# A four-layer graph network on one core: setup spread over the first element, lone pass restacked, orders within a step moved

### What does this kernel compute?

```python
x = _layernorm(x + _L0_gnn_ref(x, adj, Wq, Wk, Wv))        # rel = adj.T * (q k^T), rows divided by their norm, times v
x = _layernorm(x + _L1_gnn_ref(x, adj, weight, bias))      # D^-1/2 adj D^-1/2 (x W) + b
x = _layernorm(x + _L2_gnn_ref(x, adj, adj, w3, u3, w4, w5, u5, ...))  # gated update, 3 steps
x = _layernorm(x + _L3_gnn_ref(x, adj, Wq, Wk, Wv, Wo, ...))           # 8 heads, masked softmax
# one step of L2:
a = adj @ h; av = concat([a, a])
z = sigmoid(av @ w3.T + h @ u3.T + b); r = sigmoid(av @ w4.T + h @ u3.T + b)
hv = tanh(av @ w5.T + (r * h) @ u5.T + b); h = (1 - z) * h + z * hv
# in L0 the norm of a row needs the sum over 512 columns of rel squared
```

### What was edited?

The loads of the first layer's two weights and of x come first, that of the adjacency later. The first matmul of element 0 needs only the first layer's product of weights; the transposes and splits of adjacency, degrees, gate weights and other weights stand at places within pass 0, in the programs of all engines. GpSimd adds the two tiles of summed squares to one, and TensorE sums that one over columns with four matmuls in place of eight. The lone pass has slots 2 and 3 in a region of its own (LONE), its loads of them wait for other things, and the output product and the last sums come one or two chunks later. In each pass the halves of the first Gram tiles, the mask-and-maximum of two chunks in step 0, a copy in the step end, and the split of the next x stand at other places.

```diff
--- before.py
+++ after.py
+        LONE = rview(0, 2, N)
...
-            sp.dma_start(adj_n[:, :, :], rows(adj)).then_inc(adj_in, 16)
-            for dst, src in ((stk0, wk0), (stq0, wq0), (stv0, wv0)):
+            for dst, src in ((stk0, wk0), (stq0, wq0)):
                 sp.dma_start(dst, rows(src)).then_inc(w0_in, 16)
             sp.dma_start(XT, xtv[0]).then_inc(xt_in, 16)
+            sp.dma_start(stv0, rows(wv0)).then_inc(wv0_in, 16)
+            sp.dma_start(adj_n[:, :, :], rows(adj)).then_inc(adj_in, 16)
+            sp.dma_start(XIN, xv[0]).then_inc(x_in, 16)
...
-                        if n == 2:
+                        if n == 2 and i is None:
+                            sp.wait_ge(a_ps, t * 6 + 6)
+                        elif n == 2:
                             sp.wait_ge(qk_ps, t * 4 + 4)
...
-                            sp.dma_start(f32(STK[c * HD:(c + 1) * HD, slot, :, :]),
+                            sp.dma_start(f32(stacked(slot, i is None)[c * HD:(c + 1) * HD]),
...
+                gp.wait_ge(sq_s, i * 3 + 2)
+                nc.gpsimd.tensor_tensor(REL[:, 0], REL[:, 0], REL[:, 2], ALU.add).then_inc(sq_s, 1)
...
+                    if i == 0:
+                        gp.wait_ge(s_dve, deg + 1)
+                        nc.gpsimd.tensor_tensor(dtmp[:, 2, :], dtmp[:, 1, :], mhalf[:, 0:NT],
+                                                ALU.pow).then_inc(s_pool, 1)
+                        gp.wait_ge(s_act, w1_h + 1)
+                        nc.gpsimd.tensor_tensor(W["w1"][:, L], st1, f32(W["w1"][:, H]), ALU.subtract).then_inc(s_pool, 1)
...
-                        if k == 13 and i is not None:
+                        if k == 11 and i is not None:
                             xT_lo(i + 1)
                 elif i is not None:
+                    other_weights()
                     xT_lo(i + 1)
...
+                if i == 0:
+                    adjacency(0)
+                    adjacency(1)
...
+                        if j == STEPS - 1:
+                            act.wait_ge(u3_ps, i + 1)
+                            xT_hi(i + 1)
...
+                    if i is not None and j < STEPS - 1:
+                        h_hi(0)
...
+            dve.wait_ge(xT_h, 1)
+            TT(HTS[:, L], XT, f32(HTS[:, H]), ALU.subtract).then_inc(xT_l, 1)
+            for name, bank, at in (("g0", G0_BANK, g0_h), ("wv0", WV0_BANK, wv0_h)):
+                dve.wait_ge(s_act, at + 1)
+                TT(W[name][:, L], ps[:, bank, :].rearrange("p (a b) -> p a b", a=DT), f32(W[name][:, H]),
+                   ALU.subtract).then_inc(s_dve, 1)
...
+            def degrees_and_sums():
+                prep(nc.vector.reduce_sum(dtmp[:, 0, :], adj_n[:, :, :], AX.X))
+                settled()
+                TS(dtmp[:, 1, :], dtmp[:, 0, :], 1.2e-38, None, ALU.max).then_inc(s_dve, 1)
+                dve.wait_ge(w2_in, 16 * 5)
+                prep(TT(st4[:, :, 0:D], st4[:, :, 0:D], st4[:, :, D:2 * D], ALU.add))
+                prep(TT(st3[:, :, 0:D], st3[:, :, 0:D], st3[:, :, D:2 * D], ALU.add))
+                settled()
+                dve.sem_inc(s_dve, 1)
+                TT(st3[:, :, 0:D], st3[:, :, 0:D], st4[:, :, 0:D], ALU.subtract).then_inc(s_dve, 1)
+                TT(st5[:, :, 0:D], st5[:, :, 0:D], st5[:, :, D:2 * D], ALU.add).then_inc(s_dve, 1)
+                TS(stu5, stu5, 0.5, None, ALU.mult).then_inc(s_dve, 1)
...
+            def gate_weights():
+                for k, name in enumerate(VIA_PSUM):
+                    dve.wait_ge(s_act, wt_h + k + 1)
+                    STT(W[name][:, L], ps[:, WT_BANK[k], :].rearrange("p (a b) -> p a b", a=DT),
+                        0.5 if name in HALVED else 1.0, f32(W[name][:, H]), ALU.mult, ALU.subtract).then_inc(s_dve, 1)
...
                     if t is not None:
-                        if j == 0:
-                            masked(B_)
-                        masked(C)
+                        masked(B_ if j == 0 else C)
                     if i is not None:
                         for d in range(DT):
                             dve.wait_ge(z_t, m + (d + 1))
                             mark("g", STT(hT[:, d], tz[:, d], -1.0, hT[:, d], ALU.add, ALU.mult))
-                    if t is not None and j > 0:
-                        masked(E)
+                    if t is not None:
+                        masked(C if j == 0 else E)
                     if i is not None:
...
+            pe.wait_ge(w0_in, 16 * 2)
+            for d in range(DT):
+                for e in range(DT):
+                    ins = mm(ps[:, G0_BANK, d * D:(d + 1) * D], stq0[:, e, d * P:(d + 1) * P], stk0[:, e, :],
+                             start=e == 0, stop=e == DT - 1)
+            ins.then_inc(s_pe, 1)
...
                     gram(0, (0,))
+                    gram(1, (0,))
                 if o is not None:
                     back(o, 15, 0)
                 if i is not None:
                     gram(0, (1,))
-                    gram(1).then_inc(s_ps, 1)
+                    gram(1, (1,)).then_inc(s_ps, 1)
...
-                    pe.wait_ge(sq_s, i * 2 + 2)
+                    pe.wait_ge(sq_s, i * 3 + 3)
                     for s in range(NT):
-                        for c in (0, 2):
-                            ins = mm(ps[:, 0, s:s + 1], REL[:, c, s * P:(s + 1) * P], ones1[:, :],
-                                     start=c == 0, stop=c == 2)
+                        ins = mm(ps[:, 0, s:s + 1], REL[:, 0, s * P:(s + 1) * P], ones1[:, :], start=True, stop=True)
                     ins.then_inc(ssq_ps, 1)
...
                     natural_tiles(6, X3T, W["wv"], 0, None)
+                    lone_score(2)
                     natural_tiles(6, X3T, W["wv"], 1, vv_ps)
-                    lone_score(2)
                     lone_score(3)
                     for k in range(CHUNKS):
-                        if k == 13:
+                        if k == CHUNKS - 1:
                             pe.wait_ge(ttr, t * TILES + TILES)
...
+                if first:
+                    pe.wait_ge(s_dve, lo_flag + 1)
+                    mm(ps[0:1, 4, 0:1], inexact[:, 1:2], ones1[:, :], start=True, stop=True).then_inc(s_pe, 1)
+                    gate_weights()
+                    pe.wait_ge(s_dve, flag + 1)
+                    lo_words = pe.value_load(any_lo[0:1, 0:1])
```

More of the change, by code:

```diff
@@ L148, in gnn_stack @@
         NW, ND = len(VIA_PSUM), len(DIRECT)
[L149 to L153, removed]
+        g0_ps, wv0_ps, adjT_ps, flag_ps, wt_ps, crow_ps = 0, 1, 2, 2 + NT, 3 + NT, 3 + NT + NW
+        g0_h, wv0_h, adjT_h, lo_sum, w1_h, wt_h, wd_h = 0, 1, 2, 2 + NT, 3 + NT, 4 + NT, 4 + NT + NW
+        g0_l, wv0_l, adjT_l, deg, w2_sum, lo_flag, flag = 0, 1, 2, 2 + NT, 3 + NT, 7 + NT, 8 + NT
+        wt_l, bv_r, biases = 9 + NT, 9 + NT + NW, 10 + NT + NW
+        consts, deg_r, w1_l, wq_s, wd_l, mask_r = 0, 5, 6, 7, 8, 7 + ND
         W3_LOADS = 4 + 1 + 8 + 2
@@ L206, in lone_bank, with stacked @@
             return 2 if k % 2 == 0 else 4
+        def stacked(slot, alone):
+            return LONE[:, slot - 2] if alone and slot >= 2 else STK[:, slot]
         def qk_bank(k, alone):
@@ L292, in xT_lo, with other_weights @@
                 nc.gpsimd.tensor_tensor(HTS[:, L], XT, f32(HTS[:, H]), ALU.subtract).then_inc(xT_l, 1)
[L294 to L303, removed]
+            def other_weights():
+                nc.gpsimd.tensor_scalar(stq, stq, float(HD) ** -0.5, 1.0, ALU.mult, ALU.mult).then_inc(s_pool, 1)
+                for k, name in enumerate(DIRECT[1:]):
+                    gp.wait_ge(s_act, wd_h + k + 1)
+                    nc.gpsimd.tensor_tensor(W[name][:, L], direct[name], f32(W[name][:, H]),
+                                            ALU.subtract).then_inc(s_pool, 1)
+                gp.wait_ge(s_pool, wd_l + ND - 1)
+                gp.wait_ge(s_pe, crow_ps + 1)
+                nc.gpsimd.tensor_scalar(mask[:, :, :], adj_n[:, :, :], -1.0, NEG, ALU.add, ALU.mult).then_inc(s_pool, 1)
             def split_x(i):
@@ L399, in xT_hi, with adjacency, other_weights @@
                 copy(HTS[:, H], XT).then_inc(xT_h, 1)
-            for s in range(NT):
-                act.wait_ge(s_pe, adjT_ps + s + 1)
[L403 to L416, removed]
+            xT_hi(0)
+            for name, bank, at in (("g0", G0_BANK, g0_ps), ("wv0", WV0_BANK, wv0_ps)):
+                act.wait_ge(s_pe, at + 1)
+                copy(W[name][:, H], ps[:, bank, :].rearrange("p (a b) -> p a b", a=DT)).then_inc(s_act, 1)
+            def adjacency(s):
+                act.wait_ge(s_pe, adjT_ps + s + 1)
+                copy(adjT[:, H, s], ps[:, ADJ_BANK[s], :]).then_inc(s_act, 1)
+            def gate_weights():
+                for k, name in enumerate(VIA_PSUM):
+                    act.wait_ge(s_pe, wt_ps + k + 1)
+                    nc.scalar.activation(W[name][:, H], ps[:, WT_BANK[k], :].rearrange("p (a b) -> p a b", a=DT), ACT.Copy,
```

(144 more changed lines are left out.)

86 lines of the change are left out of this document (19 added, 67 removed).

### What does the profiler show before the change?

The page is one execution under the profiler, slowest core; times in us unless marked ns, Lnnn a source line. Parts: engine busy times, 40 slices in busy tenths (PEclk is TensorE's granted clock), DMA queues, the critical chain, the costliest instruction groups (busy, mean ns, idle before and its releaser), DMA issues.

```text
span 2172.4 us, 34703 instructions
## 1 busy us (share of the span) xinstructions
PE 2058.5 (95%) x12342; PEld 1651.1 (76%) x12342; DVE 1573.2 (72%) x3441; ACT 1251.9 (58%) x2501; POOL 1016.2 (47%) x1138
## 2 busy tenths in 40 slices
PE   6789999999999999999999999999999999999976
PEld 4667787877878777787877878787787877778754
DVE  5566777687777777777777777767777776877756
ACT  3235656566564665646566565656656566564645
POOL 3113545445355554535545354554635454453545
PEclk8899999999999999999999999999999999999989
DMA  4002112030121203022120212212011120311222
GB/s 131 1 20 55 25 49 60 25 73 31 40 50 40 69 20 69 27 53 49 40 69 20 62 27 59 50 36 72 21 45 44 40 69 20 69 40 40 49 49 59
DMA packets 65632, 101.16 MB, mean 47 GB/s; under 512 B 11440, under 2 KB 31152, under 8 KB 65456
## 3 DMA queue, kind: packets, MB, share of 16 engines
q1 hardware_dynamic: 65456, 98.87, 17.9%
HBM read 23.34 MB, written 8.39 MB: 15 GB/s over the span
## 4 chain that ended last, share of the span: by engine, by line
PE 81%; DVE 8%; ACT 5%; issue 3%; POOL 2%; DMA 1%; SPq 1%; DVEq 0%; POOLq 0%; ACTq 0%
PE ps L958 17%; PE ps L960 16%; PE ps L959 16%; PE ps L980 12%; PE ps L1066 8%; PE ps L1050 4%; PE ps L1086 4%; DVE fa L937 1%; DVE fa L936 1%; ACT fa L430 1%; PE ps L1170 1%; PE ps L1353 1%; DVE fa L736 1%; POOL fa L328 1%; DVE fa L930 1%
## 5 line engine op out<-in xcount | busy, mean ns | idle before, releaser
L322 POOL TENSOR_TENSOR rsum<-esum,mhalf 128x2 f32<-128x2 f32 x256 | 211.1, 825 | 623.6 <-ACT fa L430 623.6
L736 DVE CUSTOM_DVE_ANT_0 fa<-ps,mask 128x512 f32<-128x512 f32 x512 | 332.3, 686 | 200.7 <-PE ps L1050 189.7
L328 POOL TENSOR_SCALAR fa<-fa,rsum 128x512 f32<-128x512 f32 x512 | 444.6, 881 | 53.0 <-POOL rsum L322 53.0
L430 ACT ACTIVATE fa<-fa,nmax 128x512 f32<-128x512 f32 x512 | 367.0, 725 | 54.6 <-DVE nmax L736 54.6
L425 ACT COPY pT<-ps 128x512 f32<-128x512 f32 x480 | 279.3, 585 | 194.4 <-PE ps L1066 194.3
L1066 PE MATMUL ps<-ident,fa 128*128 128x128 f32 x1920 | 285.9, 275 | 21.0 <-POOL fa L328 10.8
L1066 PEld LDWEIGHTS ps<-ident,fa 128*128 128x128 f32 x1920 | 227.7, 141 | 100.7 <-issue 26.0
L723 DVE TENSOR_TENSOR ra<-ps,ra 128x512 fp32r<-128x512 f32 x224 | 151.2, 687 | 186.7 <-ACT ra L554 93.5
L980 PE MATMUL ps<-adjT,ra 128*128 128x512 f32 x1024 | 260.6, 404 | 13.5 <-DVE ra L857 8.3
L980 PEld LDWEIGHTS ps<-adjT,ra 128*128 128x128 f32 x1024 | 191.9, 191 | 68.8 <-issue 9.0
L317 POOL TENSOR_TENSOR rstd<-veps,mhalf 128x2 f32<-128x2 f32 x128 | 98.2, 773 | 166.6 <-DVE veps L703 166.6
(11 more groups left out here) (195 smaller groups left out, 4738.8 us busy)
## 6 DMA issues: line engine op xcount, KB each, us to landing
ra<-ra SPq DMA_DIRECT2D x512, 128.0 KB, 2.4
fa<-in_x_T SPq DMA_DIRECT2D x17, 512.0 KB, 4.7
fa<-in_x SPq DMA_DIRECT2D x17, 512.0 KB, 3.9
out<-fa SPq DMA_DIRECT2D x15, 512.0 KB, 3.1
fa<-in_L_gnn_w_w SPq DMA_DIRECT2D x3, 512.0 KB, 8.6
adj_n<-in_adj SPq DMA_DIRECT2D x1, 1024.0 KB, 5.8
fa<-in_L_gnn_u_w SPq DMA_DIRECT2D x2, 256.0 KB, 9.2
out<-xn SPq DMA_DIRECT2D x2, 256.0 KB, 2.1
```

What stands on the lines that cost most here:

```text
L322: nc.gpsimd.tensor_tensor(rsum[:, 2 * k:2 * k + 2], esum[:, 2 * k:2 * k + 2], mhalf[:, 4:6], ALU.pow).then_inc(rs_r, 1)
L328: nc.gpsimd.tensor_scalar(SC[:, g], SC[:, g], rsum[:, 2 * k + u:2 * k + u + 1], 1.0, ALU.mult, ALU.mult).then_inc(nrm, 1)
L430: nc.scalar.activation(SC[:, s % RING], SC[:, s % RING], ACT.Exp, bias=nmax[:, s:s + 1], scale=-1.0, accum_out=esum[:, s:s + 1]).then_inc( ...
L736: nc.vector.tensor_tensor_reduce(out=SC[:, s % RING], in0=ps[:, (4 if i is not None else lone_bank(k)) + u], in1=mask[:, 2 * (k % 8 // 4) ...
```

### What were the times without the change?

| | |
|---|---|
| time, median of 3 runs | 2173.65 us (2171.86 to 2174.0) |
| profiled execution: its own time, span | 2174.16 us, 2172.4 us |
| busy: PE, PE weight loads, DVE, ACT, POOL | 95%, 76%, 72%, 58%, 47% |
| chain that ended last, by engine | PE 81%, DVE 8%, ACT 5%, issue 3%, POOL 2% |
| mean granted TensorE clock | 0.986 of full |

### What was predicted before the run?

TensorE was taken to bound the second to second last pass, a chain of waits pass 0 and the lone pass. Setup 13, squares 13, lone pass 5 and orders 4 sum to 35 us: 2173.65 to about 2138 us, range 2119 to 2155.

### What happened to the run time?

Faster: a run takes 2.5% less time than it did.

The kernel after takes 2118.67 us (median of 4 runs, 2114.17 to 2119.88) against 2172.76 us before; the ratio is 0.9748, with a 95% interval of 0.9731 to 0.9764. That is 54 us less, where 35 were predicted.

The account below looks back on a forecast made before the run.

Parts of the forecast that it names:

- the moves within a pass: Orders within a step, in the steady passes: TensorE has little idle time left, so 4 us over 15 passes.
- the lone pass: At the end: second round of stacking loads earlier, 4 us counted, and moved output product, 1 us; together 5 us.
- the setup: Before element 0 and in pass 0: start 20 us earlier, 7 us given back, net 13 us.
- the column sums: Sums of squares on TensorE: about half of 1.95 us goes, 0.98 us in each of 16 passes; 13 us counted.
- the closing of idle slivers: Second to second last pass: besides removed matmul work, the only way to shorten these TensorE-bound passes; no size of its own.
- 7 us would be given back: Pass 0: moved setup work between dependent steps of element 0 costs 7 of the 20 us.
- GpSimd's third addition: Squares, each pass: one 128x512 addition near 0.88 us, hidden behind the matmuls of U and Q.
- strongest way to the other side: TensorE waits 2 us more for GpSimd in 16 passes; setup and lone-pass gains vanish: near 2185 us; slower 0.03.
- the second round of loads: Lone pass: letting slots 2 and 3 go at once brings these stacking DMAs about 5 us forward, 4 counted.
- the later output product: Lone pass: moving the output product is worth 1 us.

### Why was the prediction wrong?

The direction was right and the time, 2118.67 us, lies just under the range of 2119 to 2155 us that went with the forecast of 2138 us. Of the four terms of the 35 us, the moves within a pass brought 23 us more than was counted and the lone pass some 5 more, the setup 7 and the column sums 4 less; that the sum missed by only 19 us is in part luck.

**Main cause of the 54 us: the moves within a pass.** Made alone in the kernel before, they brought it from 2172.76 to 2144.55 us (ratio 0.9857, 0.9841 to 0.9874) and the distance from pass to pass from 128.60 to 126.78 us, which over 15 passes is 27 us. The prediction had counted 4 us, arguing that TensorE has little idle time left. That is the step that failed. It had itself named the closing of idle slivers as one of two ways to shorten these passes, and that mechanism was right; their price was not. TensorE was 98% busy in a steady pass, but it waited six times in each, and three of these waits went: 0.37 us (a copy of transposed probabilities on ScalarE), 0.32 us (the low part of h from VectorE) and 0.24 us (h itself). These three, 11.4 us in all over 290 to 1900 us, were in the trace of the kernel before, and what stood ahead of their releasers is just what the change moves away. Each was made by order alone: a mask before which VectorE idles 2.41 us for scores stood ahead of the update of h; a 1.04 us copy of the next x stood ahead of the copy of probabilities. With the mask order alone put back the distance grew by 0.64 us, with the copy of x by 0.64 us, with the copy of h and the Gram halves by 0.52 us, and with the first two the wait that belongs to each came back in the list and no other; with the third the wait for the low part of h came back.

**A wait cost more than the idle time beside it.** 0.93 us of booked idle per pass went, and the pass got 1.82 us shorter. In one step end before the change the timeline of TensorE reads

```profile
480.11 0.60 PE L1066 MATMUL ps<-ident,fa 128*128 128x128 f32 x4
480.94 0.66 PE L1353 MATMUL ps<-ident,fa 128*128 128x128 f32 x4 [0.24 <-DVE fa L937]
481.64 0.47 PE L958 MATMUL ps<-ra,W_u 128*128 128x512 f32 x1
```

and after it

```profile
460.30 0.60 PE L1140 MATMUL ps<-ident,fa 128*128 128x128 f32 x4
460.74 0.60 PE L1451 MATMUL ps<-ident,fa 128*128 128x128 f32 x4
461.10 0.48 PE L1026 MATMUL ps<-ra,W_u 128*128 128x512 f32 x1
```

From the first row's start to the third's it is 1.53 us before and 0.80 us after: 0.73 us for a wait that the profile books at 0.24. The rows show how: back to back, groups start 0.44 and 0.36 us apart although each is booked at 0.60 us, so their booked times overlap; with the wait they start 0.83 and 0.70 us apart, so that overlap is gone in front of the waiting group and behind it.

**Setup: 13 us were forecast, and alone it is worth about 6.** That the first product starts some 20 us earlier was right (30.57 to 10.46 us). That 7 us would be given back, by VectorE's sums ahead of a split and by engines that work in order, was the right mechanism and too small a size. With the spread setup alone the start was 19.0 us earlier, the column sums of pass 0 13.5 us, and those of pass 1 6.6 us; the time fell by 4 to 8 us. So 12.4 us went, and most of them are in TensorE's waits of that run: 6.5 us ahead of the column sums and 4.0 us ahead of the last gate weight's transposes. Setup work that once ran beside loads now stands in line on VectorE, ScalarE and GpSimd between dependent steps of element 0.

**Part of pass 0 is TensorE's clock.** The profile of the kernel after has pass 1's column sums 14.2 us earlier, not the 6.6 us of the spread setup alone (where the granted clock from 80 to 160 us was 0.96, near the 0.95 of the kernel before). The kernel with the mask order put back runs the same instructions in pass 0, for no attention runs there, and still came to them 4.0 us later (158.1 against 154.2 us). Its granted clock from 80 to 160 us was 0.91, that of the kernel after 1.00 (the kernel after first; the columns: stretch; its length, busy us and counts of PE, PEld, DVE, ACT, POOL; granted clock; DMA share; GB/s):

```profile
80.00:160.00 80.00, 70.24 (x326) 55.01 (x326) 47.31 (x81) 29.61 (x45) 19.10 (x14) 1.00 0.05 15
```

```profile
80.00:160.00 80.00, 70.59 (x289) 54.66 (x288) 43.68 (x72) 29.12 (x44) 18.13 (x14) 0.91 0.04 14
```

Where it fell, 512-column matmuls in the timelines follow each other every 0.43 us instead of every 0.235 us: the lower and the upper of the two levels, 1.2 and 2.4 GHz. It fell there behind each of three pauses in which TensorE was busy for 1.77 or 1.78 of 4 us (84, 108 and 132 us; granted clock 0.57 to 0.59 in the 4 us behind each); in the kernel after the like pause at 108 us (1.77 of 4 us) was followed by 1.00. Behind the column sums of pass 0, two more kernels with the same first element, but for the order of two Gram halves in the second, pair off alike: 153.8 us at 1.00 with the stacking put back, 158.2 us at 0.91 with the copy of h and the Gram halves put back. At the start of element 0 the same shows in the spacing alone, for the granted clock reads 1.00 there: with the spread setup alone, and with the copy of the next x put back, the first products of 512 columns follow each other every 0.43 us, in the kernel after every 0.235 us, and the transposes behind these products start 5.2 and 5.3 us after the first of them, against 2.9 us. The Trainium skill, "TensorE: Matmul & The Clock Gate", section "What's actually happening", says that the same kernel starts with a different number of slow matmuls from run to run. These starts agree with it: eleven or twelve slow products in two runs, none in the kernel after. So some 2 us of what the setup alone gave back against the kernel after were clock, and its share in one run is known to some 4 us. A part of the 4.5 us by which the profiled run beat its median may be this: its mean granted clock was the highest of the four, 0.991 against 0.988 to 0.990.

**Column sums: 13 us were forecast; on top of the moves they are worth 9.** The kernel after and the kernel before with the moves alone differ in the steady passes in these sums, in GpSimd's third addition, and in one thing that the change drops in every pass: a wait of the stacking loads for the value product. With that wait put back, together with the stacking, the distance stayed at 126.21 us, so it counts for nothing here. The distances are 126.20 against 126.78 us, 0.58 us per pass, 8.7 us over 15. At their place they save more: 0.95 us for 1.84. What is missing is lost at the transposes of h at the end of step 1: what stands ahead of them comes about 0.9 us earlier than with the moves alone, the product behind them 0.56 us; no wait is booked there, and the cause stays open. That GpSimd's third addition stays hidden in the steady passes was right, though it takes 1.29 us and not 0.88: TensorE waits for it once, 7.8 us in pass 0, where the addition stands behind setup work. The forecast's strongest way to the other side, a wait of 2 us for that addition in every pass, did not come; by its own terms (32 us more, 13 and 4 less) it would have ended near 2189 us, not 2185.

**Lone pass: 5 us were forecast, 10.7 came in the profile.** The forecast counted 4 us for the second round of loads and 1 us for the later output product. In the profiles the stretch up to the first value product fell from 37.87 to 32.03 us, which is the loads, 5.8 us; that from the third value product to the last fell from 14.53 to 9.85 us, which is the output product and the last sums, 4.7 us, with part of it a granted clock of 0.88 before and 1.00 after. With the stacking put back the lone pass took 7.9 us more, 6.2 of them up to the first value product and 1.6 by a lower clock, and the median of time rose by 4 us. The loads were sized about right, the output product at a fifth.

In sum: about 27 us of moves, 9 of column sums, 9 to 11 of the lone pass and 6 to 14 of the setup and the rest of pass 0, by run, make the 54 us of the medians and the 60 us of the two profiles.

### What carries over to other kernels?

On an engine that is 98% busy, list its waits in one steady pass, and for each look at what stands directly ahead of the releasing instruction on the other engine: a long copy, or a mask that itself waits, could go elsewhere here at no cost in work. Price such a wait above the idle time that the profile books, here at about twice, times the number of passes. Work moved out of a serial setup into the first pass is not free even where engines idle: look at which dependent chain it will stand in, here the squares and the gate weights.

### What did the runs show of the hardware?

A recorded wait of 0.24 us cost 0.64 us per pass when it was put back, and one of 0.37 us likewise 0.64 us; the step end above shows why, with groups booked at 0.60 us that start 0.36 to 0.44 us apart when nothing waits. The same instructions of pass 0 took 4.0 us longer in one run than in another at a lower granted clock (0.91 against 1.00 from 80 to 160 us). The steady passes showed nothing of it (granted clock 1.00): but for the first, about 1.3 us longer, their distances repeat within 0.2 us in a run (0.3 in one), which parts causes of half a microsecond that times scattering by 2 to 8 us from run to run cannot part.
